# Fewer identity products in the opening of a two-layer transformer kernel

### What is the reference?

```python
mod = (_silu(L0_c) @ L0_wmod).reshape(L0_c.shape[0], 6, 1, -1)
sa, ca, ga, sb, cb, gb = (mod[:, 0], mod[:, 1], mod[:, 2], mod[:, 3], mod[:, 4], mod[:, 5])
ga = (2 * (ga >= 0) - 1) * jnp.maximum(jnp.abs(ga), 0.25)
h = _layernorm(x, axis=-1) * (1 + ca) + sa
Q = jnp.einsum('bsd,kd->bsk', h, Wq) + bq
K = jnp.einsum('bsd,kd->bsk', h, Wk) + bk
V = jnp.einsum('bsd,od->bso', h, Wv) + bv
attn = softmax(causal(Q K^T * scale));  x = x + ga * (attn @ V)
...
```

### What does the change do?

Two counts of identity products change: the first group, ahead of the transposes of the projection weights, has twelve products in place of fourteen; the group ahead of the first token transposes has one in place of three. The third group, of two products ahead of the projections, stays.

```diff
             pe.wait_ge(ident_ready, 1)
-            stay_warm(3, 14)
+            stay_warm(3, 12)
             pe.wait_ge(ld_attn0, 48)
...
             mod_column(bank[1][:, 1:2], 0, 1).then_inc(mod_psum, 1)
-            stay_warm(3, 3)
+            stay_warm(3, 1)
```

### What does the profiler show before the change?

The page is one execution under the profiler, slowest core; times in us unless marked ns, Lnnn a source line. Parts: engine busy times, 40 slices in busy tenths (PEclk is TensorE's granted clock), DMA queues, the critical chain, the costliest instruction groups (busy, mean ns, idle before and its releaser), DMA issues.

```text
span 358.5 us, 5724 instructions
## 1 busy us (share of the span) xinstructions
PE 341.8 (95%) x2031; PEld 244.0 (68%) x2031; DVE 280.4 (78%) x626; ACT 225.3 (63%) x323; POOL 59.9 (17%) x104
## 2 busy tenths in 40 slices
PE   7989899999999889989989999999999999999996
PEld 7756667877795223653657777777777779866555
DVE  3679988678773437697999999899989998548763
ACT  2344233343235766575898888888888888555462
POOL 3115010001010000260022202322422232001000
PEclk9999999999999999999999999999999999999999
DMA  7500000011100325000000000000000000000102
GB/s 210 131 1 3 2 1 3 0 29 31 31 0 3 87 59 117 0 3 0 0 2 1 2 0 0 0 0 0 0 0 0 0 2 0 2 1 2 29 29 60
DMA packets 11880, 7.53 MB, mean 21 GB/s; under 512 B 4426, under 2 KB 10195, under 8 KB 11859
## 3 DMA queue, kind: packets, MB, share of 16 engines
q1 hardware_dynamic: 11280, 7.25, 7.9%
q10 hardware_dynamic: 578, 0.00, 0.1%
HBM read 3.05 MB, written 1.05 MB: 11 GB/s over the span
## 4 chain that ended last, share of the span: by engine, by line
PE 83%; DVE 8%; ACT 7%; issue 1%; POOL 0%; POOLq 0%
PE b L1633 15%; PE sc L1613 13%; PE turn L1624 7%; PE b L1390 7%; PE sc L1365 6%; PE sc L1454 3%; PE sc L1673 3%; PE turn L1690 2%; PE b L1690 2%; PE sc L1293 2%; PE turn L1377 2%; DVE mx L948 2%; PE b L1377 2%; PE turn L1466 1%; PE turn L1335 1%; PE turn L1461 1%
## 5 line engine op out<-in xcount | busy, mean ns | idle before, releaser
L1633 PE MATMUL b<-v,pT 128*128 128x128 f32 x512 | 62.5, 275 | 0.0
L1633 PEld LDWEIGHTS b<-v,pT 128*128 128x128 f32 x512 | 59.8, 192 | 0.6 <-issue 0.5
L1113 DVE TENSOR_SCALAR band<-scores 128x2048 uint8<-128x2048 f32 (+1 forms) x51 | 56.9, 1171 | 0.9 <-ACT scores L690 0.9
L1613 PE MATMUL sc<-ybuf,qbuf 128*128 128x512 f32 x120 | 54.0, 592 | 0.0
L690 ACT ACTIVATE scores<-sc 128x1024 f32<-128x1024 f32 x32 | 32.7, 1027 | 17.4 <-PE sc L1613 14.5
L1390 PE MATMUL b<-v,pT 128*128 128x128 f32 x272 | 36.4, 280 | 2.0 <-DVE pT L959 2.0
L1390 PEld LDWEIGHTS b<-v,pT 128*128 128x128 f32 x272 | 32.8, 191 | 5.8 <-DVE pT L959 3.7
L1613 PEld LDWEIGHTS sc<-ybuf,qbuf 128*128 128x128 f32 x120 | 21.7, 190 | 22.0 <-issue 22.0
L740 ACT ACTIVATE pT<-turn 128x1024 f32<-128x1024 f32 x32 | 32.8, 1026 | 6.0 <-PE turn L1624 6.0
L1624 PEld LDWEIGHTS turn<-ident,probs 128*128 128x128 f32 x256 | 29.4, 141 | 9.8 <-issue 7.9
L1624 PE MATMUL turn<-ident,probs 128*128 128x128 f32 x256 | 33.3, 273 | 1.4 <-ACT pT L740 1.2
(11 more groups left out here) (276 smaller groups left out, 576.4 us busy)
## 6 DMA issues: line engine op xcount, KB each, us to landing
qT<-ybuf SPq DMA_DIRECT2D x24, 128.0 KB, 2.3
xres<-in_L_attn_x SPq DMA_DIRECT2D x4, 256.0 KB, 4.7
out<-xres SPq DMA_DIRECT2D x4, 256.0 KB, 2.3
wmod<-in_L_wmod SPq DMA_DIRECT2D x2, 192.0 KB, 4.3
wmod<-in_L_wmod SPq DMA_DIRECT2D x1, 384.0 KB, 5.2
wfc_raw<-in_L_ffn_w_fc SPq DMA_DIRECT2D x4, 64.0 KB
wpr_raw<-in_L_ffn_w_proj SPq DMA_DIRECT2D x1, 256.0 KB
wqkv<-in_L_attn_W_qkv SPq DMA_DIRECT2D x1, 192.0 KB, 4.8
```

The costliest lines, as they stand in the source:

```text
L1113: last = nc.vector.tensor_scalar(steps8[:, k, a:b], scores[:, u, a:b], BAND_EDGES[k] / SCALE1, float(BAND_FLIPS[k]), ALU.is_ge, ALU.mult)
L1613: last = mm(bank[c], qbuf[:, u, :], kT[:, c * C:(c + 1) * C], start=True, stop=True)
L1633: last = mm(bank[6 + u][:, 0:P], pT[:, k // TPC, k % TPC, :], v[:, k, :], start=(k == 0), stop=(k == T - 1))
```

### How long did it take before?

| | |
|---|---|
| time before, median of three | 360.84 us (360.18 to 361.53) |
| the profiled execution's own time | 360.72 us |
| its span | 358.5 us |
| PE busy | 341.8 us, 95% of the span |
| DVE busy | 280.4 us, 78% |
| ACT busy | 225.3 us, 63% |
| chain that ended last, share of PE | 83% |
| line 1293 (`stay_warm`) on that chain | 2% |

### Faster or slower?

Change in run time: -0.25%.

| | before | after |
|---|---|---|
| time, median | 360.86 us (360.16 to 363.04) | 360.04 us (359.41 to 361.05) |
| ratio | | 0.9975, 95% interval 0.9963 to 0.9986 |
| the profiled execution's own time | 360.72 us | 360.39 us |
| its span | 358.5 us | 358.3 us |
| PE busy | 341.8 us | 340.9 us |

The change makes the kernel 0.25% faster by the ratio of the runs, and the medians lie 0.82 us apart. The interval of the ratio leaves 1 out.

A forecast was written before the change was run, and what follows sets the result against it. TensorE was taken to set the pace in the opening, down to VectorE's normalization. Two places at about 0.52 us, 1.04 us together, less 0.15 us of loss, gave about 0.9 us: 359.9 us, between 358.9 and 361.3.

The forecast's parts named there:

- The main cause: In the opening, the chain of waits runs through TensorE unbroken from 1.83 us; four fewer records in each place save about 0.52 us.
- The floor: Token transposes would start near 8.6 us, just behind VectorE's normalization, which ends at 8.47 us.
- the pace doubles at the same time in either kernel: TensorE stays busy until its step from 1.2 to 2.4 GHz, around 6.5 us, so the rise was expected unchanged.
- Two terms of the sum that cancelled: Eight fewer records in the opening gain 1.04 us at 0.13 us each; 0.15 us of loss is allowed.
- come off the fast end: The two products taken from the first group would be fast ones, their four records worth about 0.52 us.
- when the weights are there: Last weights, issued at 2.73 us with loads up to 3.4 us, arrive about 6.1 us, before the first group ends.
- The feared other side: TensorE idles and falls back to slow pace; projections and first scores lose some 3 us, 362.9 us; over 0.5% slower: 0.08.

### Why the prediction came out right, and which of its steps did not

**The sum and the time.** The forecast was a gain of 0.9 us, to 359.9 us. Measured were 360.04 us against 360.86 us, a ratio of 0.9975 (0.9963 to 0.9986). The main cause is the one named: ahead of the first token transposes TensorE works off its instructions in order, and four matmul records fewer in each of two places let it reach them earlier. In the traces they start at 8.63 us in place of 9.37 us, and what follows runs 0.79 us earlier until 29 us. With a disturbing block of GpSimd moved away in both kernels, the old opening took 360.75 us and the new one 360.06 us: 0.69 us remain with nothing but the two counts changed. The intervals of those two, each against before, overlap a little (0.9979 to 1.0021 and 0.9950 to 0.9983), but seven of twelve executions of the old opening took longer than the longest of the new one.

Eight traces show where time is made. Apart from the kernel without a first group, the span is a constant plus the start of the token transposes, plus some 0.6 us where one normalization of VectorE near 30 us is stretched:

| identity products, first + second group | doubling of pace (weight loads from 333 to 192 ns), us | token transposes start (first weight load), us | longest normalization, ns | span, us | span less start, us |
|---|---|---|---|---|---|
| 14 + 3 (before) | 6.4 | 9.37 | 378 | 358.5 | 349.1 |
| 14 + 3, GpSimd block moved | 4.6 | 8.57 | 347 | 357.7 | 349.1 |
| 14 + 1 | 7.5 | 9.51 | 946 | 359.3 | 349.8 |
| 12 + 3 | 5.3 | 8.56 | 948 | 358.3 | 349.7 |
| 12 + 1 (after) | 5.5 | 8.63 | 948 | 358.3 | 349.7 |
| 12 + 1, GpSimd block moved | 6.8 | 8.75 | 348 | 357.9 | 349.2 |
| 12 + 0 | 6.4 | 8.46 | 379 | 357.6 | 349.1 |
| 0 + 1 | 15.6 | 9.51 | 949 | 362.1 | 352.6 |

**The floor was named rightly.** The prediction put the token transposes just behind VectorE's first normalization. The chain after the change (start us, us, what) shows just that:

```profile
7.46 1.12 DVE nrm L839 x4
8.59 0.04 issue
8.63 0.66 PE turn L1313 x4
```

With the last product of the second group taken out as well, the time was 360.05 us (ratio 0.9979, 0.9964 to 0.9993), so little more is to be had from these products. It is not nothing in every execution: with twelve products and one, and the pace doubling as late as 6.8 us, the token transposes started at 8.75 us, 0.34 us behind the normalization's end at 8.41 us, with the last product between. The times do not resolve what that is worth.

**The step that failed: the pace doubles at the same time in either kernel.** It doubled at 6.4 us before and at 5.5 us after. The change can't have done that, since up to 5.5 us TensorE executes the same products in both. It is a matter of the single execution: the same 28 records of fourteen products took 4.74, 5.54 and 6.12 us in three kernels with the same start at 1.83 us. The Trainium skill, TensorE: Matmul & The Clock Gate, Part 1 (The HAM clock gate), says that the moment of the transition varies from run to run because the monitor's window does not restart with the kernel. The traces agree that it varies; the page gives plus or minus 500 ns, and here it lay anywhere from 4.6 to 7.5 us, so for this kernel the wider, measured spread holds.

**Two terms of the sum that cancelled.** The prediction priced eight records at 0.13 us, 1.04 us together, and took off 0.15 us of loss, right behind naming the steps that follow the token transposes. Both were off. The 0.13 us is a group's duration divided by its records, and it holds the end of the last one: on the chain six fast records take 0.78 us and two take 0.33 us, so one more costs 0.11 us, and eight are 0.89 us. And nothing was lost in those steps: the lead was 0.79 us at the token transposes and still 0.80 us at 28 us. That 1.04 - 0.15 also comes to 0.89 us is luck.

**What a product is worth.** That the records of the first group come off the fast end was right where the pace doubled at 6.4 us. In the kernel with twelve products and none, the pace doubled at 6.4 us, as before, and the weight transposes behind the first group came at 6.95 us on the chain in place of 7.37 us: 0.42 us for four records. How much of the 0.89 us arrives depends on the execution, because the normalization is the floor. Where the pace doubled at 4.6 us, even seventeen products let the token transposes start at 8.57 us, 0.15 us behind the normalization's end at 8.42 us, and the change could gain no more than that. Where it doubled at 6.4 us they started at 9.37 us, and 9.37 - 0.89 = 8.48 us, an estimate, is about the floor. That a record taken away ahead of a late doubling saves its slow 0.21 us (in the kernel without a first group two slow records take 0.64 us on the chain and four 1.06 us) is not shown. With twelve products in the first group the token transposes started between 8.46 and 8.75 us in four traces, with fourteen between 8.57 and 9.51 us in three. Nine of the twenty executions after the change have the same shortest span, 357.4 us, and took 359.41 to 359.59 us; of all 72 executions of the kernel before the shortest took 359.84 us. So the 0.9 us is by this estimate about the most that one execution gains, not a constant, and the measured interval (0.14% to 0.37%) does not tell how far below it the mean lies.

**A smaller slip: when the weights are there.** They were put at about 6.1 us. TensorE waited for the last of them until 6.51 us after the change. It cost nothing at the end, because the normalization was later still.

**The feared other side did not come.** TensorE does idle, 0.26 us after the change, and the weight loads behind the idle time stay at the fast pace. Without the first group altogether the slow projections and scores do come, though not by falling back: TensorE started at 6.29 us at the slow pace and kept it until 15.6 us, and the kernel took 364.33 us, ratio 1.0089.

**What was not foreseen: the stretch near 30 us.** After the change one normalization of VectorE took 948 ns in place of 340 beside GpSimd's block of memsets and selections, and hid 0.56 us of the gain in the profiled execution: the lead fell from 0.80 to 0.24 us. It occurred in four of the six traces with that block in its old place, also with fourteen products in the first group, so it is not tied to the change; in both traces with the block moved to 11 to 14 us it is absent. That GpSimd's block causes it is supported by this, not proved, since two traces with the block in place lack it too.

### What carries over to other kernels?

Count the products that warm the engine up to the moment when something else becomes the bound: beyond it they cost 0.11 us a record here, and short of it they cost nothing. A first group that is far too short is worse than one that is too long: without it this kernel lost 4.3 us, while the four products taken out here had cost 0.8 us by the medians. No count between none and twelve was run. And before a difference of a few tenths of a microsecond between two profiles is explained by the change, compare stage by stage: here two single executions differed by 0.2 us where the medians differed by 0.8.

### What did the runs show of the hardware?

The profile's granted clock reads 1.00 in the slow stretch as well. The kernel without a first group, windows of TensorE: its busy time, records, granted clock, DMA share and GB/s; then the weight loads of its identity products, min/median/max ns:

```profile
8.00:10.00 2.00, 2.00 (x10) 1.00 1.06 332
```

```profile
L1293 PEld LDWEIGHTS sc<-ident x6: 333/333/333, 9.1 to 12.3; 128*128 128x128 f32 x6
```

Ten records in 2 us, 0.2 us each, with weight loads of 333 ns at a written clock of 1.00, are about half the pace of the stretches where the same loads take 192 ns and a record 0.11 us. Of the two levels, 1.2 and 2.4 GHz, this stretch is at the lower one by its durations, so the pace has to be read from durations here.

The stretched normalization of VectorE and its neighbour on GpSimd, in the timeline after the change:

```profile
30.13 0.79 POOL L478 TENSOR_SCALAR_AFFINE_SELECT expert_sel<-expert_sel 8x512 bf16<-8x512 bf16 x1
```

```profile
30.06 0.95 DVE L839 TENSOR_SCALAR nrm<-xres,mv,rstd 128x128 f32<-128x128 f32 x1
```

The normalization ends at 31.01 us, just behind the selection at 30.92 us, and the selection itself takes 0.66 us where it stands alone. The Trainium skill, SBUF — State Buffer, SBUF: two separate sides, describes a pair of ports that VectorE and GpSimd share as an exclusive lock, which goes to whichever instruction starts first, where VectorE's instruction is in a two-port mode or has two inputs in SBUF while GpSimd reads there. The end of the wait fits such a lock; which mode this normalization ran in, no run here shows. That the first to start wins does not fit these rows, by which the normalization started 0.07 us ahead of the selection. In the kernel before, the selection starts at 30.92 us and the same normalization is not stretched:

```profile
30.85 0.34 DVE L839 TENSOR_SCALAR nrm<-xres,mv,rstd 128x128 f32<-128x128 f32 x1
```

There too the two start 0.07 us apart. GpSimd's spans are rough, so the order can't be settled, and the cause of the stretch stays open.
